# First batch's operand stacks in two halves, first loads from two queues, and a token-major residual stream in SBUF

**Profile.** How to read it: one execution, slowest core, us unless ns; L and a number is a source line. 1 busy time by engine, 2 the same in 40 slices (tenths; PEclk the granted TensorE clock), 3 DMA queues, 4 the chain that set the end, 5 groups by cost and what they waited for, 6 DMA issues and landing times. The chain is left out here.

```text
span 432.7 us, 10451 instructions; the slowest of 8 cores (426.3 to 432.7 us)
## 1 busy us (share of the span) xinstructions
PE 391.9 (91%) x3772; PEld 276.9 (64%) x3772; DVE 334.8 (77%) x759; ACT 299.1 (69%) x605; POOL 186.7 (43%) x288
## 2 busy tenths in 40 slices
PE   6689977999988999999999799988999999988877
PEld 5444433458875677565446577676777787677676
DVE  4778996884147585989998799998898998966645
ACT  1327774885335474865787788999899998969642
POOL 6277661000010032131586856755858573821102
PEclk9668998999999999999999899999999999999989
DMA  6633231400001112223001161010000101010000
GB/s 159 176 104 117 62 100 22 135 4 2 1 0 41 36 25 55 53 74 85 5 5 25 31 181 39 2 38 3 20 21 14 27 2 39 2 39 14 2 14 24
DMA packets 26929, 19.42 MB, mean 45 GB/s; under 512 B 4192, under 2 KB 23648, under 8 KB 26880
## 3 DMA queue, kind: packets, MB, share of 16 engines
q1 hardware_dynamic: 24288, 17.59, 15.5%
q10 hardware_dynamic: 2592, 1.18, 1.1%
HBM read 8.60 MB, written 0.52 MB: 21 GB/s over the span
## 5 line engine op out<-in xcount | busy, mean ns | idle before, releaser
L608 DVE TENSOR_REDUCE attention_row_max<-psum 128x2 f32<-128x512 f32 x128 | 81.9, 684 | 17.9 <-PE psum L523 17.1
L652 ACT ACTIVATE attention_prob<-psum 128x512 f32<-128x512 f32 x128 | 71.8, 599 | 27.9 <-PE psum L553 23.1
L1505 POOL TENSOR_TENSOR local_qk<-local_terms 128x256 f32<-128x256 f32 x64 | 46.4, 745 | 28.6 <-DVE local_terms L1330 28.5
L1517 POOL TENSOR_TENSOR local_rlength<-local_length_held,base_minus_half 128x8 f32<-128x8 f32 x32 | 53.4, 1669 | 2.7
L1457 ACT ACTIVATE local_prob_q<-psum,local_bias,local_rlength 128x128 f32<-128x128 f32 x128 | 48.6, 468 | 4.6 <-DVE local_bias L1365 4.3
L85 PE MATMUL psum<-local_w_qkv_parts,local_shifted_parts 128*128 128x512 f32 x144 | 46.1, 431 | 4.0 <-DVE local_terms L1330 1.5
L85 PE MATMUL psum<-network_hid,network_h_parts 128*128 128x512 f32 x192 | 47.2, 399 | 0.1
L553 PE MATMUL psum<-attention_q_stack,attention_k_stack 64*128 64x256 bf16 x256 | 41.6, 280 | 4.9 <-ACT attention_prob L652 2.3
L523 PE MATMUL psum<-attention_k_stack,attention_q_stack 64*128 64x256 bf16 x256 | 40.8, 283 | 3.3 <-DVE attention_row_max L608 1.9
L1330 DVE TENSOR_TENSOR local_terms<-psum,local_rotary 128x512 f32<-128x512 f32 x64 | 41.0, 682 | 0.8 <-ACT local_squares L1416 0.7
L85 PEld LDWEIGHTS psum<-network_hid,network_h_parts 128*128 128x128 f32 x192 | 35.1, 188 | 9.6 <-issue 1.7
(11 more groups left out here) (203 smaller groups left out, 955.2 us busy)
## 6 DMA issues: line engine op xcount, KB each, us to landing
attention_q_stack<-attention_qk_part SPq DMA_DIRECT2D x48, 64.0 KB, 2.0
attention_k_stack<-attention_qk_part SPq DMA_DIRECT2D x30, 64.0 KB, 2.0
local_v_middle<-local_v SPq DMA_DIRECT2D x12, 132.0 KB, 2.3
local_w_qkv<-in_local_w_qkv SPq DMA_DIRECT2D x2, 768.0 KB, 6.3
attention_k_stack<-attention_qk_part ACTq DMA_DIRECT2D x18, 64.0 KB, 2.3
network_whole<-in_ffn_h SPq DMA_DIRECT2D x1, 1024.0 KB, 6.1
network_hid<-in_ffn_h SPq DMA_DIRECT2D x1, 1024.0 KB, 5.6
gated_w<-in_gated_w SPq DMA_DIRECT2D x2, 384.0 KB, 4.0
```

The source lines that it names most:

```text
L608: self.nc.vector.tensor_reduce(self.row_max[m % 2][:, :, 2 * u + e], self.scores_q[e], AX.X, ALU.max).then_inc(self.max_found, 1)
L652: self.nc.scalar.activation(self.prob[u % 4][:, e, :, :], self.scores_k[e], ACT.Exp, scale=float(HD) ** -0.5).then_inc(self.exp_done, 1)
L1505: nc.gpsimd.tensor_tensor(to[:, :, e, :], own[:, :, e, :], other[:, :, 1 - e, :], ALU.add).then_inc(self.added, 1)
L1517: nc.gpsimd.tensor_tensor(self.rlength[m % T_RING][:, use, :], self.length2_held[:, use, :], self.consts["minus_half"][:, 0:LHEADS], ALU.p ...
```

**Starting point.**

| What | Value |
|---|---|
| Median of 3 runs | 435.94 us (435.26 to 436.49) |
| Span of the profiled execution, slowest core | 432.7 us (cores: 426.3 to 432.7) |
| TensorE matmul busy | 391.9 us (91%) |
| VectorE busy | 334.8 us (77%) |
| ScalarE busy | 299.1 us (69%) |
| GpSimd busy | 186.7 us (43%) |
| L608, VectorE row maximum, 128x512, x128 | 81.9 us, 684 ns each |
| L652, ScalarE exponential, 128x512, x128 | 71.8 us, 599 ns each |
| network_whole, a load of 1 MB, issue to landing | 6.1 us |
| DMA of stretch 0 to 12 us | 0.62 of 16 engines, 148 GB/s |
| DMA of stretch 12 to 24 us | 0.64 of 16 engines, 180 GB/s |

**Computes.**

```
x = LN(x + attn0(x))       # 16 heads of 8, rotary q and k, softmax over 256 keys, projection
x = LN(x + ffn0(x))        # silu(x w1) * (x w2), gelu(h1), gelu(h2), w3; hidden width 512
x = LN(x + attn1(x))       # 16 heads of 8, qkv bias, head mask, softmax, projection and bias
x = LN(x + local(x))       # two layers: shifted tokens, 8 heads of 64, windows of 64, gated network
attn: q, k, v = x @ w_qkv;  p = softmax(q k^T / sqrt(8));  out = (p v) @ w_o
LN(x) = (x - mean(x)) / sqrt(var(x) + 1e-5)
```

**Patch.** q's and k's weights and the rotary table of the first batch are loaded from two queues. The first batch's steps from the rotary terms to the three parts run for q and for k apart, and its stack copies are issued in programs of their own. The residual stream is also held token-major in SBUF (a load of 0.5 MB), VectorE adds the projection to it, and the normalised values are written over it; TensorE's residual and bias matmuls go, and GpSimd adds the second layer's output bias to the stream. The lists of all five engines are new. Of these only SyncE's is shown.

```diff
-K_BY_ACT = (0, 4, 6)
+K_BY_ACT = (4, 6)
+FIRST_K_BY_SP = 2
...
+    def load_first(self, queue, which):
+
+        w = self.weights[0]
+        queue.dma_start(self.w_qk[0][:, 2 * which:2 * which + 2, :], w["w_qk"][:, 2 * which:2 * which + 2, :]).then_inc(self.qk_weights_in[which], 16)
+        if which == 0:
+            queue.dma_start(self.cos_sin[:, :, :], w["cos_sin"]).then_inc(self.cos_sin_in, 16)
...
+    Q_ADDED, Q_PART1, Q_REST, Q_PART2, Q_PART3 = range(1, 6)
+
+    def first_vector(self, dve, which):
+        nc, q_step = self.nc, self.first_q_step
+        dve.wait_ge(self.qk_taken, which + 1)
+        if which:
+            dve.wait_ge(q_step, self.Q_ADDED)
+        nc.vector.tensor_tensor(self.qk[:, which, :], self.qk_terms[:, which, 0, :], self.qk_terms[:, which, 1, :],
+                                ALU.add).then_inc((q_step, self.added)[which], 1)
+        yield
+        if which:
+            dve.wait_ge(self.part1, 1)
+            dve.wait_ge(q_step, self.Q_REST)
+        else:
+            dve.wait_ge(q_step, self.Q_PART1)
+        nc.vector.tensor_tensor(self.qk_rest[:, which, :], self.qk[:, which, :], self.qk_part[:, 0, which, :],
+                                ALU.subtract).then_inc((q_step, self.rest_done)[which], 1)
+        yield
+        if which:
+            dve.wait_ge(self.part2, 1)
+            dve.wait_ge(q_step, self.Q_PART3)
+        else:
+            dve.wait_ge(q_step, self.Q_PART2)
+        nc.vector.tensor_tensor(self.qk_part[:, 2, which, :], self.qk_rest[:, which, :], self.qk_part[:, 1, which, :],
+                                ALU.subtract).then_inc((q_step, self.part3)[which], 1)
+        yield
+
+    def first_scalar(self, act, which):
+        nc, q_step = self.nc, self.first_q_step
+        if which:
+            act.wait_ge(self.added, 1)
+            act.wait_ge(q_step, self.Q_PART1)
+        else:
+            act.wait_ge(q_step, self.Q_ADDED)
+        nc.scalar.copy(self.qk_part[:, 0, which, :], self.qk[:, which, :]).then_inc((q_step, self.part1)[which], 1)
+        yield
+        if which:
+            act.wait_ge(self.rest_done, 1)
+            act.wait_ge(q_step, self.Q_PART2)
+        else:
+            act.wait_ge(q_step, self.Q_REST)
+        nc.scalar.copy(self.qk_part[:, 1, which, :], self.qk_rest[:, which, :]).then_inc((q_step, self.part2)[which], 1)
+        yield
+
+    def first_stacks(self, queue, which, places):
...
+
+        stack, parts = ((self.q_stacks[0], Q_PARTS), (self.k_stacks[0], K_PARTS))[which]
+        made = (((self.first_q_step, self.Q_PART1), (self.first_q_step, self.Q_PART2), (self.first_q_step, self.Q_PART3)),
+                ((self.part1, 1), (self.part2, 1), (self.part3, 1)))[which]
+        for part in range(3):
+            for place in places:
+                if parts[place] == part:
+                    queue.wait_ge(self.filled_by_dve, 2)
+                    queue.wait_ge(*made[part])
+                    queue.dma_start(stack[place:P:PLACES, :, :], self.qk_part[:, part, which, :]).then_inc(self.stack_in[part], 16)
+                    yield
...
-        nc, w, rotary = self.nc, self.w[layer], layer == 0
+        nc, w = self.nc, self.w[layer]
 
         for m in self.batches(layer):
             pe.wait_ge(self.o_ready, m + 1)
             if m == 0:
                 pe.wait_ge(self.w_in[0], 16 * self.N_LOADS[0])
             self.take_misc(pe, (self.y_taken, m + 1))
-            first = SEQ * (m % BATCH)
             for t in range(2):
-                ts, y = slice(P * t, P * t + P), self.misc[:, D * t:D * t + D]
-                nc.tensor.matmul(y, self.o_sb[:, ts], w["wo"][:, :], start=True, stop=False)
-                if not rotary:
-                    nc.tensor.matmul(y, self.ones_row[:, :], self.wo_bias[:, :], start=False, stop=False)
-                mm = nc.tensor.matmul(y, self.xT[:, first + P * t:first + P * t + P],
-                                      self.consts["ident"][:, :], start=False, stop=True)
+                mm = nc.tensor.matmul(self.misc[:, D * t:D * t + D], self.o_sb[:, P * t:P * t + P], w["wo"][:, :],
+                                      start=True, stop=True)
             mm.then_inc(self.y_done, 1)
             yield
             pe.wait_ge(self.ln.z_ready, 2 * (m + 1))
             self.take_misc(pe, (self.x_written, m + 1))
             for t in range(2):
-                mm = nc.tensor.transpose(self.misc[:, P * t:P * t + P], self.ln.z[:, t, :], self.consts["ident"][:, :])
+                mm = nc.tensor.transpose(self.misc[:, P * t:P * t + P], self.stream[m % BATCH][:, t, :], self.consts["ident"][:, :])
...
+            y = self.stream[m % BATCH]
+            dve.wait_ge(self.y_done, m + 1)
+            dve.wait_ge(*self.stream_ready(m))
+            self.nc.vector.tensor_tensor(y, self.misc[:, 0:2 * D].rearrange("p (t d) -> p t d", t=2), y,
+                                         ALU.add).then_inc(self.y_taken, 1)
+            yield
             dve.wait_ge(self.y_taken, m + 1)
-            self.ln.find_stats(self.nc, dve, self.y_sb, m + 1)
-            yield
-            at_least(dve, self.zt_done, m)
-            self.ln.apply(self.nc, dve, self.y_sb, m + 1)
+            self.ln.find_stats(self.nc, dve, y, m + 1)
+            yield
+            self.ln.apply(self.nc, dve, y, m + 1, y)
...
-            act.wait_ge(self.y_done, m + 1)
-            at_least(act, self.ln.z_ready, 2 * m)
-            nc.scalar.copy(self.y_sb[:, :, :], self.misc[:, 0:2 * D].rearrange("p (t d) -> p t d", t=2)).then_inc(self.y_taken, 1)
-            yield
...
-    TAIL = "y 0, y 1, stats 0, rstd 0, apply 0, turn 0, take 0, stats 1, rstd 1, apply 1, turn 1, take 1"
+    TAIL = "y 0, y 1, sum 0, stats 0, rstd 0, apply 0, turn 0, take 0, bias 0, sum 1, stats 1, rstd 1, apply 1, turn 1, take 1, bias 1"
...
-                        nc.tensor.matmul(self.psy[h][:, t, :], self.hid2[:, k, first + P * t:first + P * t + P], self.w3[:, k, :],
-                                         start=(k == 0), stop=False)
-                    mm = nc.tensor.matmul(self.psy[h][:, t, :], self.of_half(h)[:, P * t:P * t + P],
-                                          self.consts["ident"][:, :], start=False, stop=True)
+                        mm = nc.tensor.matmul(self.psy[h][:, t, :], self.hid2[:, k, first + P * t:first + P * t + P], self.w3[:, k, :],
+                                              start=(k == 0), stop=(k == HB - 1))
...
+            if kind == "sum":
                 dve.wait_ge(self.y_done, h + 1)
-                self.ln.find_stats(nc, dve, self.psy[h], h + 1)
+                nc.vector.tensor_tensor(y, self.psy[h], y, ALU.add).then_inc(self.summed, 1)
...
+            elif kind == "bias":
+                if h == 0:
+                    pool.wait_ge(*self.before.bias_in)
+                pool.wait_ge(self.zt_done, h + 1)
+                bias = self.before.wo_bias[:, :].rearrange("p (t d) -> p t d", t=1).to_broadcast([P, HT, D])
+                nc.gpsimd.tensor_tensor(self.stream[h], self.stream[h], bias, ALU.add).then_inc(self.biased, 1)
...
     "sync": one_by_one(
-        "network 1, project0 3, network 1, project0 2, peaks0 1, project0 1, network 1, peaks0 1, project0 3, peaks0 "
-        "1, network 1, peaks0 1, project0 3, peaks0 1, project1 1, peaks0 2, loads 1, peaks0 1, project1 3, peaks1 1, "
-        "project1 3, peaks1 2, project1 3, peaks1 1, project1 1, loads 1, project1 2, peaks1 4, prep0 2, loads 1, "
-        "gated0 1, prep0 1, gated1 1, prep0 1, gated2 1, prep1 1, gated3 1, prep1 1, gated4 1, prep1 1, gated5 1, "
-        "prep1 1, gated4 1, gated5 1, gated6 1, gated7 1"),
+        "network 4, loads 1, first0 1, first1 1, first0 3, first1 1, first0 2, project1 1, project0 3, peaks0 1, "
+        "project0 1, peaks0 1, project0 2, peaks0 1, project0 1, peaks0 1, project0 2, peaks0 4, project1 3, loads 1, "
+        "project1 1, peaks1 1, project1 2, peaks1 1, project1 1, peaks1 1, project1 2, peaks1 1, project1 3, peaks1 "
+        "3, loads 1, peaks1 1, prep0 1, loads 1, prep0 1, gated0 1, prep0 1, gated1 1, prep0 1, gated2 1, prep1 1, "
+        "gated3 1, prep1 1, gated4 1, prep1 1, gated5 1, prep1 1, gated4 1, gated5 1, gated6 1, gated7 1"),
     "tensor": one_by_one(
...
+    stream_all = base("stream", [P, BATCH, SEQ // P, D])
+    stream = [stream_all[:, b, :, :] for b in range(BATCH)]
...
             sp.dma_start(xT[:, 0:SEQ], x[:, 0:SEQ]).then_inc(x_in[0], 16)
+            attention.load_first(sp, 1)
             attention.load(sp, 0)
...
+                sp.dma_start(stream_all[:, :, :, :], d["x_tokens"].rearrange("(b t p) d -> p b t d", b=BATCH, p=P)).then_inc(stream_in, 16)
+                yield
...
+                "first0": attention.first_stacks(sp, 0, range(MAX_PLACE)),
+                "first1": attention.first_stacks(sp, 1, range(FIRST_K_BY_SP)),
...
+            attention.load_first(act, 0)
             follow({
...
```

(45 more changed lines are left out.)

77 lines of the change are left out of this document (40 added, 37 removed), and 231 rows, old and new, of the table ORDERS.

**Predicted.** The first scores wait for operand stacks, then VectorE's row maxima pace the layer; TensorE limits at 90 to 110 us, VectorE is nearly full at 200 to 220. 435.9 - 1 (start) - 3.5 (matmuls) + 2 (sums) = 433.4 us, range 428 to 438.5.

**Outcome.** Change in run time: +2.4%.

The changed kernel takes 445.22 us (445.01 to 447.13, 4 runs) against 436.14 us of the kernel before in the same comparison (435.26 to 436.49): a ratio of 1.0243, 95% interval 1.0202 to 1.0283. The forecast was 433.4 us, range 428 to 438.5.

A forecast was written before the change was run, and what follows sets the result against it.

The forecast's parts named there:

- The start: Up to the first scores: last stack could land about 14 us, 4 us earlier; loads ahead cut this to 1 us off.
- the 1 us for the start: Saving counted up to the first scores, after bulk loads ahead of SyncE's stack copies eat into the 4 us.
- the sentence on the slower side: Slower, chance 0.23: loads hold first stacks to about 20 us, VectorE pays all sums near 200 us; about 439 us.
- The chain in halves: First batch's parts: ten steps of about 0.35 us, nothing in between, end near 11 us; before, 15.82.
- The residual: Attention layers and network: 12.4 us of TensorE matmuls go, counted 3.5 us; VectorE's twelve sums, about 4.8 us, cost 2.
- The new lists: Step order of all engines: may move waits either way, small beside the rest of the sum; no time given.

**Why the prediction was wrong.**

**The start: right mechanism, far too small.** The prediction saw that SyncE issues over 3 MB of loads ahead of its stack copies (the DMAs that put the first batch's q and k in place), said that this would eat most of a 4 us gain, and took 1 us off for the start. Instead the first score came 7.0 us later (median of eight cores, 19.0 to 26.0 us), and 4 to 5 us of loss stayed to the end. The loads ahead of the copies are the main cause of the slower kernel: moving only the network weights ahead of the first stack copies, in the kernel before, gave 441.29 us against 436.62 (ratio 1.0124, 1.0092 to 1.0155), about half of the change's loss. Putting the bulk behind those copies in the changed kernel, with the steps that use it moved back, brought it from a ratio of 1.0243 to 1.0148 (440.15 us), with intervals that just touch. The step that failed is the 1 us for the start, a gain cut short at about zero: a 1 MB load had landed in 6.1 us, so three times that ahead of the copies was good for some 18 us after 6 us, that is for a first score near 24. A delay stood only in the sentence on the slower side, with 20 us for the stacks; the last copies landed at 25.61 us on the slowest core.

**The chain in halves: no other work in between.** The prediction let ten steps of 0.35 us run without the identity or a fill, to end near 11 us, for a gain of 4 us at the first score. The steps took 0.36 to 0.43 us each, but the new list of VectorE still has the identity's conversion and two fills (0.91 and 1.76 us) between them. With the bulk put behind the copies the last part was finished at 13.7 to 17.2 us over the cores, and the chain from first sum to last part took 6.9 us on the best core, against 6.3 in the kernel before. The first score came at 18.1 us in the median against 19.0; three other kernels with late bulk gained 1.5 to 2.1 us. One core shows 4.1 us (15.87 against 19.93), but it is the earliest of the one kernel and the latest of the other. So even without the bulk the start was good for about 1 to 2 us, not 4, and the changed kernel never gets them.

**The residual: a saving that was not there.** 12.4 us of TensorE's matmuls were to give 3.5 us, and VectorE's sums to cost 2. With this part alone in the kernel before the time rose to 437.11 us against 434.74 (ratio 1.0051, 1.0015 to 1.0086): up about 2 us instead of down 1.5. In the stretch from the second attention layer's first attention output to its last write of xT, VectorE was busy 52.58 of 57.0 us and TensorE 49.98 (core 3), so VectorE, which got the work, was the fuller one. And the room on TensorE was not free. Where TensorE had been busy 4.00 of 4 us, it was busy 2.94 of 4 with the residual moved, and then its granted clock was 0.50 (1.2 GHz) for 10.2 us on that core and for 3.4 us on four others, against none before. The stretch took 56.8 us where the clock stayed at full speed and up to 60.8 where it fell. That the gap brings the fall fits these traces, but no run tried it by itself, and other cores had the gap without a fall.

**The new lists: not small beside the rest.** The prediction put the newly laid lists of steps aside as small beside the rest of the sum. In the same stretch, on cores at full clock, the kernels with the old lists took 56.1 us, or 56.8 with the residual in SBUF, with an early start or a late one; both kernels with the new lists took 60.2 us. So about 3.4 us of that stretch go with the new lists. The slowest core of the changed kernel took 62.5 us: a spell of 6.8 us at clock 0.50 makes the other 2.3, nearly all of it time in which VectorE waits for TensorE (its wait ahead of the sums is 2.9 us in place of 0.7, its work is the same). VectorE's groups say what the new lists hold: one local maximum and two row maxima more inside the stretch (2.4 us), and eight normalisations at a mean of 584 ns in place of 339 (2.0 us). Which of these is worth how much was not tried by itself; the lists as a whole were compared by these traces, not by a run that changed only them.

The normalisations are slow where GpSimd works beside them. In the changed kernel (timeline of core 3) they start inside a GpSimd instruction over 128x256:

```profile
228.24 1.43 POOL L1567 TENSOR_TENSOR local_qk<-local_terms 128x256 f32<-128x256 f32 x2
...
228.67 1.08 DVE L130 TENSOR_SCALAR base_stream<-base_stream,attention_mean_var,attention_rstd 128x128 f32<-128x128 f32 x2
```

With the residual alone in the kernel before, the same pair of instructions, in place on the same tensor, meets no such instruction and takes 0.59 us:

```profile
232.25 1.67 POOL L1526 TENSOR_TENSOR local_rlength<-local_length_held,base_minus_half 128x8 f32<-128x8 f32 x1
...
232.75 0.59 DVE L130 TENSOR_SCALAR base_stream<-base_stream,attention_mean_var,attention_rstd 128x128 f32<-128x128 f32 x2
```

The Trainium skill, page "SBUF — State Buffer", section "Who interferes with whom", has VectorE's and GpSimd's shared ports as a lock, held for a whole instruction, which tensor_scalar can run into. The pair at 228.67 us fits that: its second instruction started at 228.98, just behind GpSimd's second one (228.92 to 229.67), and ended at 229.76, after 0.78 us in place of 0.34. The pair at 232.75 us ran at full speed inside a GpSimd instruction of 1.67 us over 8 columns; there the trace does not follow the page, and not every overlap costs.

What adds up: bulk 1.24% and residual 0.51% are 1.75%, and both together in the kernel before measured a ratio of 1.0204 (442.94 us), with 0.5 MB of bulk more. The changed kernel, at 1.0243, has the slower second layer on top and the small gain of the start against it.

**What to carry to other kernels.**

Look at what a queue issues ahead of the first copies that everything waits for: here 2.3 MB of loads, of which the kernel before uses the first MB from 25.9 us, the second from 45.5 and the rest from 64.7 (core 3), cost 5 us of 436, kept to the end. When loads are moved later, move each engine's first use as well; an engine that follows a fixed list stops for a late load (8.6, 7.2 and 4.7 us in three trials), whatever it could do in the meantime. Work taken from TensorE and given to VectorE did not pay where VectorE was the fuller one, and the room on TensorE came with a lower clock on some cores. Compare all cores before a gain is read off one: here one core showed 4.1 us where the median was 0.9.

**What the runs showed of the hardware.**

- Issuing a DMA isn't a fixed price. SyncE issued a 64 KB stack copy in 0.53 to 0.74 us before; behind more than 3 MB of loads the first one took 5.36 us (4.0 to 6.2 over the cores) and those from 19 us on 0.53 again. With the early bulk in the kernel before the first took 1.2 to 3.1 us, and the copies landed 6.6 to 8.2 us after their issue in place of 2.0 (core 3).
- A second queue did not pass the bulk: the stack copies of ScalarE's queue took 7.0 us to land in place of 2.3, while all bulk loads were on SyncE's. The Trainium skill, page "DMA: Bandwidth & Descriptors", section "Issuing engines are not separate DMA queues", says that DMAs of all issuing engines share the same 16 engines and interleave; the 7.0 us agree.
- Two VectorE normalisations over 128x128 from SBUF to SBUF took 1.08 us beside GpSimd's instructions over 128x256 and 0.59 us without them. One that reads PSUM took 0.40 us both inside such an instruction (at 284.14 us) and alone (at 306.42; changed kernel, core 3).
- TensorE's granted clock fell to 0.50 between 200 and 240 us on 12 of 32 profiled cores of the four kernels with the residual in SBUF that the tables show, for 3.4 to 10.2 us, and on none of the 16 of the two without it.
- The first projection, which waits for the first weights, began at 7.25 us on the slowest core of the changed kernel and at 4.27 us on that of the kernel before. The medians of eight cores are alike (4.8 and 4.8 us); the range is 4.0 to 7.3 us with two queues and 4.3 to 5.0 before. Why single cores are late with two queues is not explained.
